# Two stacked recurrences: wider column tiles, TensorE's sweeps without a loop, and work moved off GpSimd

## What was changed

A product is cut into tiles of 64 output units in place of 32, so it is half as many matmuls. TensorE's steps stand one after the other, both the six first ones and the 36 full ones. The bias, leak and start vectors lie in front of x in one input, so the first transfer brings both, and transfers are queued in another order. The squares of the first steps go to ScalarE and their slopes to VectorE, in steps 3 to 6; ScalarE copies z in the last sweep. The products of x are made one step at a time, the last two between the first recurrent products, and the powers of the leak are made later.

```diff
-QUAD = 32
+TILE = 64
...
         def _(sp):
             sp.dma_start(wx_sb[:, :, :], wx).then_inc(wx_loaded, DMA_INC)
-            sp.dma_start(x_cols[:, 1:3], x[:, 1:3]).then_inc(x_loaded[6], DMA_INC)
             sp.dma_start(wh_sb[:, :, :], wh).then_inc(wh_loaded, DMA_INC)
-            sp.dma_start(x_cols[:, 5:8], x[:, 5:8]).then_inc(x_loaded[2], DMA_INC)
+            sp.dma_start(x_part(x_sb, 3, 5), x_part(x, 3, 5)).then_inc(x_loaded[0], DMA_INC)
+            sp.dma_start(x_part(x_sb, 5, 8), x_part(x, 5, 8)).then_inc(x_loaded[2], DMA_INC)
...
         def _(pool):
...
-            for u in range(-1, FULL - 1):
-                state = h1[1][:, :, 1:CHUNKS] if u == -1 else h1[u % 2][:, :, 0:CHUNKS - 1]
-                pool.wait_ge(h1_known, NC * (u + 2))
-                nc.gpsimd.tensor_tensor(early_squares[u + 1][:, :, :], state, state, ALU.mult).then_inc(early_squared, 1)
...
-            for k in range(STEPS):
-                pool.wait_ge(gate_ready, gates(LAST + k - 1) + 1)
-                nc.gpsimd.tensor_copy(out_cols[:, k, :, :], z[k % 2][:, :, :]).then_inc(z_kept, 1)
...
             def product(out, rows, w, c, o, start=False):
-                for j in range(P // QUAD):
-                    last = nc.tensor.matmul(out[QUAD * j:QUAD * (j + 1)], w[:, c, o * P + QUAD * j:o * P + QUAD * (j + 1)], rows,
+                for j in range(P // TILE):
+                    last = nc.tensor.matmul(out[TILE * j:TILE * (j + 1)], w[:, c, o * P + TILE * j:o * P + TILE * (j + 1)], rows,
                                             start=start, stop=False, skip_group_check=True)
...
+            def full_step(u, fed, multiplied, states, multiply=product):
+                recur1(u, states, multiply)
+                pe.wait_ge(z_ready, multiplied)
+                multiply_z(u + 1, False, multiply)
+                pe.wait_ge(h0_fed, fed)
+                recur0(u + LAG, None, multiply)
...
-            multiply_x(5, 1)
+            multiply_x(5)
             pe.wait_ge(x_loaded[6], DMA_INC)
-            multiply_x(6, 1)
-            multiply_x(7, 1)
-            pe.wait_ge(x_loaded[0], DMA_INC)
-            multiply_x(0, 1)
+            multiply_x(6)
+            multiply_x(7)
             pe.wait_ge(wh_loaded, DMA_INC)
             pe.wait_ge(xw_ready, 1)
             recur0(-2, 0)
-            multiply_x(1, 1)
+            pe.wait_ge(x_loaded[0], DMA_INC)
+            multiply_x(0)
             pe.wait_ge(xw_ready, 2)
             recur0(-1, NC)
+            multiply_x(1)
             pe.wait_ge(x_loaded[2], DMA_INC)
-            multiply_x(2, 1)
-            multiply_x(3, 2)
-            pe.wait_ge(w1z_loaded, DMA_INC)
-            with pe.Fori(0, BEGUN // 2):
-                for t in range(2):
-                    pe.wait_ge(h0_fed, t + 1)
-                    recur0(t)
-                    pe.wait_ge(z_ready, t + 1)
-                    multiply_z(t - 1, alone=True)
-                pe.sem_inc(h0_fed, -2)
-                pe.sem_inc(z_ready, -2)
-            pe.wait_ge(h0_fed, 1)
+            multiply_x(2)
+            for t in range(BEGUN):
+                pe.wait_ge(h0_fed, t + 1)
+                recur0(t)
+                if t == 0:
+                    pe.wait_ge(w1z_loaded, DMA_INC)
+                elif t == 1:
+                    multiply_x(4)
+                pe.wait_ge(z_ready, t + 1)
+                multiply_z(t - 1, alone=True)
+                if t == 0:
+                    multiply_x(3)
+            pe.wait_ge(h0_fed, BEGUN + 1)
             recur0(BEGUN)
-            pe.sem_inc(h0_fed, -1)
             pe.wait_ge(w1h_loaded, DMA_INC)
-            with pe.Fori(0, (STEPS1 - FULL) // 2):
-                two_steps()
+            for u in range(FULL, STEPS1):
+                full_step(u, u + LAG + 1, u + 3, NC * (u - FULL))
...
-            act.dma_start(x_cols[:, 0:1], x[:, 0:1]).then_inc(x_loaded[5], DMA_INC)
-            act.dma_start(vectors_sb[:, :], vectors).then_inc(vectors_loaded, DMA_INC)
-            act.dma_start(x_cols[:, 3:5], x[:, 3:5]).then_inc(x_loaded[0], DMA_INC)
+            act.dma_start(x_part(x_sb, 0, 1), x_part(x, 0, 1)).then_inc(x_loaded[5], DMA_INC)
+            act.dma_start(x_part(x_sb, 1, 3), x_part(x, 1, 3)).then_inc(x_loaded[6], DMA_INC)
...
                 if u < LAST:
                     square(u - 1)
+                else:
+                    nc.scalar.activation(out_cols[:, j, :, :], z[u % 2][:, :, :], ACT.Copy).then_inc(z_kept, 1)
...
-                elif u >= FULL and j < STEPS - 1:
-                    if u == FULL:
-                        dve.wait_ge(early_steps, 2 * FULL + 1)
-                    slope = add_slope(u)
-                    if j == STEPS - 2:
-                        slope.then_inc(slope_steps, 1)
+                elif j < STEPS - 1:
+                    if FULL - 1 <= u < 2 * FULL - 1:
+                        add_slope(u - FULL + 1).then_inc(early_slopes, 1)
+                    if u >= FULL and not FULL <= u < 2 * FULL - 1:
+                        slope = add_slope(u)
+                        if j == STEPS - 2:
+                            slope.then_inc(slope_steps, 1)
...
                 if u >= FULL - 1 and u < STEPS1 - 1:
                     seed1(u + 2)
+                    if FULL <= u < 2 * FULL - 1:
+                        dve.wait_ge(early_slopes, u - FULL + 2)
+                        slope = add_slope(u)
```

More of the change, by code:

```diff
@@ L27 @@
 BEGUN = FULL + 2
+VECTORS = 4 * NC
 AGREE = 2.0 ** -17
@@ L36, in place, with two_recurrences @@
     return (k + AHEAD) % STEPS
-def two_recurrences(nc, x, wx, wh, w1h, w1z, vectors, out):
+def two_recurrences(nc, x, wx, wh, w1h, w1z, out):
     fp32 = mybir.dt.float32
@@ L57, in two_recurrences @@
         w1z_sb = sb("w1z_sb", [P, NC, D])
-        x_cols = sb("x_cols", [P, STEPS, NC, CHUNKS])
-        vectors_sb = sb("vectors_sb", [P, 4 * NC])
-        bias0_cols, bias1_cols, alpha_cols, cond_cols = (vectors_sb[:, i * NC:(i + 1) * NC] for i in range(4))
+        x_sb = sb("x_sb", [P, VECTORS + STEPS * NC * CHUNKS])
+        x_cols = x_sb[:, VECTORS:].rearrange("p (k c r) -> p k c r", c=NC, r=CHUNKS)
+        bias0_cols, bias1_cols, alpha_cols, cond_cols = (x_sb[:, i * NC:(i + 1) * NC] for i in range(4))
         idle = sb("idle", [P, BANK], mybir.dt.bfloat16)
-        warm = sb("warm", [P, BEGUN + 2])
+        signals = sb("signals", [P, BEGUN + 2])
         ones = sb("ones", [P, 1])
@@ L78, in two_recurrences @@
         slopes = sb("slopes", [P, NC, CHUNKS])
-        early = sb("early", [P, NC, CHUNKS - 1])
-        early_squares = [sb(f"early_squares_{u}", [P, NC, CHUNKS - 1]) for u in range(FULL)]
+        early_squares = [sb(f"early_squares_{u}", [P, NC, CHUNKS]) for u in range(FULL)]
         partly = sb("partly", [P, NC, CHUNKS])
@@ L101, in state1, with square_place, x_product, x_part @@
             return ends1 if u % STEPS == STEPS - 1 else h1[u % 2]
+        def square_place(u):
+            return early_squares[u + 1][:, :, :] if u < FULL - 1 else squares[:, u % 2]
         def sum0(t):
             return acc0[t % 2][:, 0:NC * CHUNKS]
[L106 to L112, removed]
+        x_banks = [mixed[:, 1, :], acc1[1][:, 0, :], acc1[1][:, 1, :], acc1[0][:, 0, :], acc1[0][:, 1, :], mixed[:, 0, :], acc0[0], acc0[1]]
+        def x_product(k):
+            return x_banks[k][:, 0:NC * CHUNKS].rearrange("p (o r) -> p o r", o=NC)
+        def x_part(tile, begin, end):
+            return tile[:, VECTORS * (begin > 0) + begin * NC * CHUNKS:VECTORS + end * NC * CHUNKS]
         x_loaded = {first: sem(f"x{first}_loaded") for first in (5, 6, 0, 2)}
@@ L142, in two_recurrences @@
         slope_steps = sem("slope_steps")
-        early_squared = sem("early_squared")
-        early_steps = sem("early_steps")
+        early_slopes = sem("early_slopes")
         z_kept = sem("z_kept")
@@ L189, in _ @@
             pool.memset(ones[:, :], 1.0).then_inc(cleared, 1)
-            pool.wait_ge(leak_made, 2 + STEPS.bit_length() - 1)
-            nc.gpsimd.tensor_copy(early[:, :, :], leak_steps[:, :].unsqueeze(2).broadcast_to([P, NC, CHUNKS - 1])).then_inc(early_steps, 1)
-            for u in range(-1, FULL - 1):
-                state = h1[1][:, :, 1:CHUNKS] if u == -1 else h1[u % 2][:, :, 0:CHUNKS - 1]
-                pool.wait_ge(h1_known, NC * (u + 2))
-                nc.gpsimd.tensor_tensor(early_squares[u + 1][:, :, :], state, state, ALU.mult).then_inc(early_squared, 1)
[L196 to L200, removed]
-            for k in range(STEPS):
-                pool.wait_ge(gate_ready, gates(LAST + k - 1) + 1)
-                nc.gpsimd.tensor_copy(out_cols[:, k, :, :], z[k % 2][:, :, :]).then_inc(z_kept, 1)
         @block.tensor
@@ L214, in whole_product, with multiply_x @@
                 return nc.tensor.matmul(out, w[:, c, o * P:(o + 1) * P], rows, start=False, stop=False, skip_group_check=True)
-            def multiply_x(k, steps):
-                bank = x_place(k, steps)
+            def multiply_x(k):
```

(101 more changed lines are left out.)

3 lines of the change are left out of this document (removed).

## What the kernel has to compute

```python
xw = einsum('ntd,dh->nth', x, Wx) + b
h0[t] = tanh(xw[t] + h0[t-1] @ Wh)            # h0[-1] = cond
z = x + h0
gate[t] = sigmoid(h1[t-1] @ W1h.T + z[t] @ W1z.T + b1)
h1[t] = tanh(h1[t-1] * (1 - alpha) + gate[t] * z[t])    # h1[-1] = cond
out = z + h1
```

## The kernel as it stood

| what | before |
|---|---|
| time, median of 3 | 98.29 us |
| the profiled execution | 98.27 us, its slowest core's span 96.5 us |
| TensorE matmul busy | 76.7 us (79%), 4172 records |
| VectorE busy | 69.2 us (72%) |
| ScalarE busy | 55.7 us (58%) |
| GpSimd busy | 9.5 us (10%) |
| TensorE clock, 40 slices | 9999975999999999999999999999999999999999 |
| DMA busy, 40 slices | 0896000000000000000000000000000000011011 |
| instruction queues | q8 5 packets 0.08 MB, q14 5 packets 0.04 MB |
| chain that ended last | PE 31%, DVE 27%, ACT 21%, issue 12%, DMA 6% |

### Profiler output for the unedited kernel

One profiled execution on the slowest core, in us unless ns is written; L12 is line 12 of the kernel. 1 busy time (PEld: TensorE's weight loads), 2 busy tenths in 40 slices (PEclk: granted clock), 3 DMA queues, 4 the chain that ended last, 5 costly groups with the idle time before them and its releaser, 6 DMA issues.

```text
span 96.5 us, 9226 instructions; the slowest of 8 cores (94.9 to 96.5 us)
## 1 busy us (share of the span) xinstructions
PE 76.7 (79%) x4172; PEld 64.8 (67%) x4172; DVE 69.2 (72%) x363; ACT 55.7 (58%) x300; POOL 9.5 (10%) x27
## 2 busy tenths in 40 slices
PE   4998099888859798897798798878987978789760
PEld 1277099767758677777587687666867867778650
DVE  0035024799768897697987877988779889878992
ACT  1522036977847576676576766756757755655550
POOL 3001000687000000000000000000000002112110
PEclk9999975999999999999999999999999999999999
DMA  0896000000000000000000000000000000011011
GB/s 14 220 225 196 7 7 7 0 0 3 10 7 0 0 0 0 0 0 0 0 3 0 3 0 0 0 0 0 0 0 0 0 0 3 0 54 54 0 54 54
DMA packets 2026, 2.23 MB, mean 23 GB/s; under 512 B 352, under 2 KB 1504, under 8 KB 2016
## 3 DMA queue, kind: packets, MB, share of 16 engines
q1 hardware_dynamic: 1584, 1.90, 7.2%
q10 hardware_dynamic: 432, 0.20, 0.8%
HBM read 1.58 MB, written 0.52 MB: 22 GB/s over the span
## 4 chain that ended last, share of the span: by engine, by line
PE 31%; DVE 27%; ACT 21%; issue 12%; DMA 6%; ACTq 1%
PE acc L209 30%; DVE gated L446 15%; ACT h L404 9%; ACT gate L350 8%; DMA x_cols<-x_dram 6%; DVE mixed L451 5%; DVE mixed L453 2%; ACT ends L404 2%; DVE moves L485 1%; ACT gate L348 1%; DVE h L488 1%; DVE z L442 1%; PE mixed L209 1%; DVE agreeing L500 1%; ACT h L329 1%
## 5 line engine op out<-in xcount | busy, mean ns | idle before, releaser
L209 PE MATMUL acc<-h,wh_sb 128*32 128x64 f32 x1440 | 29.8, 222 | 3.2 <-issue 3.1
L209 PE MATMUL acc<-h,w1h_sb 128*32 128x64 f32 x1152 | 23.6, 222 | 10.7 <-ACT h L404 6.1
L209 PE MATMUL acc<-z,w1z_sb 128*32 128x64 f32 x1344 | 27.9, 223 | 1.2 <-issue 0.6
L209 PEld LDWEIGHTS acc<-h,w1h_sb 128*32 128x32 f32 x1152 | 17.8, 109 | 16.4 <-ACT h L404 12.5
L209 PEld LDWEIGHTS acc<-h,wh_sb 128*32 128x32 f32 x1440 | 24.5, 112 | 4.2 <-issue 3.4
L209 PEld LDWEIGHTS acc<-z,w1z_sb 128*32 128x32 f32 x1344 | 22.0, 111 | 3.3 <-DVE z L442 2.2
L446 DVE TENSOR_TENSOR gated<-gate,z 128x64 f32<-128x64 f32 x80 | 15.7, 237 | 11.1 <-ACT gate L350 10.2
L350 ACT ACTIVATE gate<-acc 128x64 f32<-128x64 f32 x70 | 11.9, 221 | 11.7 <-PE acc L209 10.7
L404 ACT ACTIVATE h<-mixed 128x64 f32<-128x64 f32 x62 | 11.4, 224 | 10.3 <-DVE mixed L451 8.7
L323 ACT ACTIVATE acc<-xw 128x128 f32<-128x128 f32 x44 | 12.5, 285 | 5.3 <-PE acc L209 5.1
L442 DVE TENSOR_TENSOR z<-x_cols,h 128x128 f32<-128x128 f32 x42 | 12.3, 294 | 1.5 <-ACT warm L375 1.3
(11 more groups left out here) (55 smaller groups left out, 46.8 us busy)
## 6 DMA issues: line engine op xcount, KB each, us to landing
out_dram<-out_cols SPq DMA_DIRECT2D x3, 128.0 KB, 1.9
wx_sb<-wx_dram SPq DMA_DIRECT2D x1, 256.0 KB, 3.3
wh_sb<-wh_dram SPq DMA_DIRECT2D x1, 256.0 KB, 5.5
w1z_sb<-w1z_dram SPq DMA_DIRECT2D x1, 256.0 KB, 6.9
w1h_sb<-w1h_dram SPq DMA_DIRECT2D x1, 256.0 KB, 7.2
x_cols<-x_dram SPq DMA_DIRECT2D x1, 192.0 KB, 6.6
x_cols<-x_dram SPq DMA_DIRECT2D x1, 128.0 KB, 4.8
x_cols<-x_dram ACTq DMA_DIRECT2D x1, 128.0 KB, 5.7
```

Source lines behind the costliest of these rows:

```text
L209: last = nc.tensor.matmul(out[QUAD * j:QUAD * (j + 1)], w[:, c, o * P + QUAD * j:o * P + QUAD * (j + 1)], rows, start=start, stop=False, s ...
```

## Expected

The prediction took a ring of waits, TensorE's h1 product, sigmoid, vector work, tanh, as the bound, no engine being full. 3.5 + 0.7 + 0.6 - 0.3 + 2.2 = 6.7 us off 98.3 gave 91.6 us, range 88.5 to 95.5.

## On the chip

Faster: a run takes 7.2% less time than it did.

The changed kernel takes 91.25 us (median; 90.32 to 92.0) against 98.12 us of the kernel before in the same comparison: a ratio of 0.9284, 95% interval 0.9236 to 0.9332, by which it is 7.0 us less. (A ratio leaves out executions that lie well above the fastest of the same kernel, as any kernel here has some; the medians take in all.) The forecast was 91.6 us. The total is right; the experiments show that nearly all of it comes from another part of the change than the one I gave it to.

What follows compares the result with a forecast made beforehand.

Steps and rivals of the forecast that it cites:

- the wider tiles: TensorE's products: streaming costs about the same in two tiles as in four; counted zero, risk 0.1 us per step either way.
- The jumps back: TensorE's loop in the steady part: fourteen of eighteen jumps cost 0.2 to 0.3 us each; unrolling saves 3.5 us.
- The stall at the start: TensorE stands 2.65 us at the start, taken for instructions not yet arrived; 2.2 us of some 4 us saved.
- the clock is low right after the stall: Remark on TensorE at the start: its clock is low right after it stands for 2.65 us; no size of its own.
- GpSimd, counted 0.7 us in the last sweep: Last sweep: GpSimd's copies slow VectorE's pair of gate products, 0.45 against 0.36 us; eight steps give back 0.7 us.
- 0.6 us early: Early steps: GpSimd's work on squares and slopes perhaps slows VectorE as much as its copies; 0.6 us in the sum.
- The slopes on VectorE: Four steps where slopes return to VectorE: some 0.1 us each beyond its slack, a loss of 0.3 us.
- The way to the other side: Straight-line code fetched while it runs, stalling 0.3 us or more per step, or unhidden weight loads: 100 us; slower 0.10.

## Looking back

### Why the number was right and its sum was not

**The main cause: tiles of 64, with half as many instructions on TensorE.** The widening of the tiles from 32 to 64 output units, made alone in the kernel before, gives 91.16 us, a ratio of 0.9278; the whole change gives 91.25 us, 0.9284. The prediction had counted "zero" for the wider tiles, because a product costs TensorE the same in either. That much holds: products follow one another by 0.46 to 0.52 us with tiles of 64 and by 0.45 to 0.47 us with tiles of 32. The step that failed is the conclusion, that the tiles are then worth nothing. They are worth 7 us in two places. At the start no core waits for instructions any more (2.3 to 3.9 us of "issue" on each core before, of which about 0.5 us at jumps of a short first loop), and the moment at which VectorE first corrects the chunk starts comes at 26.6 us in place of 31.05 us. In the steady part a sweep, from one such moment to the next, takes 14.55 us in place of 15.33 us.

**The jumps back, counted 3.5 us for unrolling.** The jump of TensorE's loop was read rightly: with tiles of 32, a product behind one begins 1.04 to 1.07 us after the last product before it, against 0.75 us elsewhere, unless the start of a sweep hides it, and a loop with half as many jumps and the same tiles takes 96.14 us, a ratio of 0.98. In the trace of before it stood as a wait of 0.41 us for ScalarE's tanh, 12 times on the slowest core. Wrong is what it was booked to. With tiles of 64 the jump is passed in 0.72 to 0.76 us at most places, where TensorE waits 0.70 us without one. Where it would wait for nothing but the product before (0.51 us), a jump makes that 0.72 us with tiles of 64 in most cases, and 1.04 us with tiles of 32. With the loop put back into the changed kernel the time is 91.74 us, so unrolling brings about 0.5 us there, and 0.25 us of each sweep by the traces. I had treated two edits as independent that remove the same loss.

That the jump is hidden by the lead of TensorE's instructions over its work, rather than shortened by another property of the 64-wide tile, has one test: with tiles of 64 and behind each matmul four semaphore instructions that nothing waits for, there is no lead, and the jump costs 0.7 us beyond the usual distance. So the wide tile as such doesn't take it away. Whether the lead goes by the number of instructions alone is not shown, as those instructions also spread the matmuls and the kernel took 663.78 us. For the stalls at the start the number is shown, by where they stand.

**The stall at the start, counted 2.2 us.** The reason given, instructions that have not arrived, is what the runs bear out. In the kernel before TensorE first stalls after 219 or 346 matmuls, on three cores after both, which is 127 apart; with 32-wide tiles and no loop at all, it stalls each time after 128 matmuls, the contents of a 16 KB instruction packet. All eight cores of before stall once more, 0.64 to 0.93 us, in the first round of the long loop; this later stall was not in the prediction. Its remark that the clock is low right after the stall holds for the slowest core alone (granted 0.67 and 0.76 in the two stretches of 3 us from 12 us on); that core corrects its starts 0.9 us after the middle one. The size was off: the wide tiles alone bring the middle core's start forward by 4.4 us. The rest of the change gives back 0.9 us of that there (27.5 us), and 1.6 us on the slowest core. Products of x now stand between the first recurrent products, which begin 1.66 and 2.2 us apart in place of 1.04 and 1.20 us; with them put ahead again the start is at 26.5 us, and the ratio is 0.9106. The slowest core also ran its first products at half speed until 10.3 us, in the execution that was traced. The transfers queued in another order brought little: with wide tiles and the old order TensorE waits 0.6 us for x on the mean of the cores, in the changed kernel 0.5 us.

**GpSimd, counted 0.7 us in the last sweep and 0.6 us early.** The first is right: with the copies put back the pair of gate products takes 0.45 us, not 0.36 us, and the time is 92.0 us, 0.75 us more. The second was too high. Four early steps take 5.5 us in place of 5.8 us in the kernel with wide tiles and GpSimd's work, 0.25 us; with the products of x put ahead as in that kernel they take 5.66 us, so as little as 0.1 us of it may be GpSimd's. The slopes on VectorE were counted at 0.3 us of loss. The stretch that holds them, from the last early product of h0 to the first correction, is 7.93 us with TensorE's loop put back into the changed kernel, against 7.74 us with the same loop and GpSimd's slopes (middle cores), a loss of 0.2 us, the squares on ScalarE included.

**The way to the other side was real.** It was said that straight-line code must be fetched while it runs and might give 100 us. With 32-wide tiles and no loop the kernel takes 130.58 us: 32 stalls, 47.0 us together on the slowest core. A sweep there has some six packets' worth of instructions and takes 21 to 24 us, about 3.7 us for each; the changed kernel needs about three packets in a sweep of 14.3 us, one in 4.8 us. By this estimate it is clear of the limit by a quarter.

The Trainium skill, page "Runtime: NRT & Kernel Launch", section "Instruction fetch mechanics", says that an engine's instructions are refilled in blocks of 16 KiB, 256 instructions, the next one while the present one is executed. The traces agree with the block: 16 KB to a packet, and 128 matmuls with their loads between stalls. The same section of the Trainium skill calls the crossing of a block mostly hidden. In the changed kernel that is so, 16 packets and no wait for "issue"; with 32-wide tiles and no loop each crossing took 1.47 us, as the instructions of a packet are used up in 2.0 to 2.4 us, and the measurement decides. That section of the Trainium skill also says that a taken branch to a target outside the present two blocks has to wait for a fetch, and gives this as a reason to prefer full unrolling where possible. Here a jump back over 768 instructions, three blocks, needed none: the kernel with four steps in the loop's body moved 6 packets in all. The loop's removal brought 0.5 us with wide tiles, and the changed kernel with narrow ones and no loop is a third slower than the kernel before.

**The account.** Wide tiles alone, 7.0 us. All the rest together, nothing in the time of the slowest core. Against wide tiles alone, three sweeps are 0.25 us shorter each without the jumps, and the part from the last correction to the end is 17.24 us in place of 17.98 us, mostly by ScalarE's copies. That is 1.5 us gained. The first correction comes 0.9 us later on the middle core and 1.6 us later on the slowest, with all that was moved at the start taken together. The forecast of the total was right by luck: the sum of 6.7 us gave 3.5 us to unrolling, which is worth 0.5 us, nothing to the tiles, which are worth 7.0 us, and foresaw no later start.

### What to carry to other kernels

When two edits could remove the same loss, the sum of their separate gains is not a forecast; ask of each row which of them would clear it alone, and make that one alone. A queue of many short instructions has a rate of its own: compare how long an engine takes for one 16 KB packet of them (2.0 to 2.4 us with 32-wide tiles and no stall, 4.8 us in this kernel's sweeps with 64-wide ones) with how fast the packets come (one in 3.7 us here) before a loop is unrolled. And an engine that shows the same busy time with half the instructions can still be the gain. Part of it shows as "issue" in its waits. The jumps did not: in the kernel before they stood as 12 waits of 0.41 us for another engine. A wait of one length that comes back at the turns of a loop and at no other step is the sign.

### What was not expected of the hardware

- A semaphore instruction between matmuls of TensorE costs far more than a place in the queue: with four of them behind each matmul, pairs of records follow one another in 0.60 to 0.64 us, whether the granted clock is 0.506 (seven cores) or 1.00 (one), and the kernel takes 663.78 us.
- A loop body of four steps with 32-wide tiles, some 770 matmuls and weight loads, was run nine times with 6 packets fetched in all, so it is kept and not fetched again; about the same work without a loop took 32 packets.
- On the slowest core of the changed kernel the first products go at half speed while the page grants the full clock (windows of 3 us: busy times of PE, PEld, DVE, ACT and POOL, granted clock, DMA share, GB/s; then its timeline):

```profile
6.00:9.00 3.00, 2.17 (x40) 2.17 (x42) 0.44 (x2) 0.52 (x2) 0.00 (x0) 1.00 0.74 240
```

```profile
8.59 1.07 PE L198 MATMUL acc<-h,wh_sb 128*64 128x64 f32 x16
...
9.44 1.07 PE L198 MATMUL mixed<-x_sb,wx_sb 128*64 128x64 f32 x16
```

These are 0.85 us apart in place of some 0.5 us, from the first one at 4.84 us until 10.3 us, with a wait of 0.86 us for x between; a core that had no such wait ran them 0.5 us apart from 4.66 us on. In other traces here a core waited 2.08 us for x after it had reached full speed and went on at full speed. Two of eight cores are late by this in the traced execution of the changed kernel, and they set its time. No run here shows why.
